# The edge-source rows of a four-layer graph network, turned from 13 iterations of two half passes into a stream of 49 groups

## The diff under test

`phase_source_rows` is written anew. It no longer uses `Pass` and `staggered`.

- The 49 groups run once each, as a stream like `Tail`'s: at step n (58 steps, no loop) x2 is made for group n, h2 for n-1, the update for n-2, norm 3 and x3 for n-3, norm 4 and fc1 for n-4, x0 and conv_lone for n-5, conv2 for n-6, the result for n-7, the scatter for n-8.
- ScalarE normalizes: twelve 128x128 activations per group, with the inverse deviation as scale and minus mean times it as bias; VectorE makes that bias tile (`nmr`). VectorE's gamma and beta are whole 128x512 operations.
- The rows of x1 and x2 (`r1`, `r2`) are no longer turned back from x1T and x2T. Each is computed a second time as a row product (`conv_lone` with the x0T tile held, `conv1` with the g1T tile held), and relu is taken on the way out of PSUM. x1T and x2T are never stored: VectorE makes g1 and g2 from PSUM in one operation, max with 0 and plus x0T. x0 is still turned.
- GpSimd keeps one of its two additions (c1+c2); c3+xs moves to VectorE. Indices are copied once for the whole stage, and GpSimd does not wait for its scatters to land; the buffers they read (`x3`, nine deep) are guarded where VectorE reuses them.
- SP loads c1, c2, c3 three groups ahead, and stores x2, r1, p, r0, r2 per group.

The core of the new code, per engine, at step n (waits that only guard the reuse of a buffer are cut):

```diff
+            def _(pool):
+                fetch(0)
+                for n in range(-1, STEPS):
+                    fetch(n + 2)
+                    m = n + 1
...
+                        nc.gpsimd.tensor_tensor(at(c1, CR, m), at(c1, CR, m), at(c2, CR, m), ALU.add).then_inc(a_made, 1)
+                    place(n - 8)
...
+            def _(v):
...
+                        nc.vector.tensor_tensor(at(xs, SR, m), at(xs, SR, m), at(c3, CR, m), ALU.add).then_inc(b_made, 1)
...
+                        nc.vector.tensor_tensor(at(X, XR, m), at(xs, SR, m), at(c1, CR, m), ALU.add).then_inc(x2_made, 1)
...
+                        statistics(0, m, X[:, m % XR, :, :])
+                    m = n - 6
...
+                        nc.vector.scalar_tensor_tensor(out=at(g2T, 2, m), in0=ps["C2"][:, :], scalar=0.0, in1=at(x0T, 3, m),
+                                                       op0=ALU.max, op1=ALU.add).then_inc(g2_made, 1)
+                    m = n - 7
...
+                        nc.vector.tensor_tensor(o, ps["O"][:, :], o, ALU.add).then_inc(o_made, 1)
+                    m = n - 3
...
+                        nc.vector.tensor_tensor(x3[:, m % X3R, :, :], X[:, m % XR, :, :], slots(w["beta"]), ALU.add).then_inc(xb_made, 1)
+                        v.wait_ge(yn_made, m + 1)
+                        nc.vector.tensor_tensor(yn[:, m % 2, :, :], yn[:, m % 2, :, :], slots(w["gamma"]), ALU.mult).then_inc(gy_made, 1)
+                    m = n - 5
...
+                        nc.vector.scalar_tensor_tensor(out=at(g1T, 2, m), in0=ps["C1"][:, :], scalar=0.0, in1=at(x0T, 3, m),
+                                                       op0=ALU.max, op1=ALU.add).then_inc(g1_made, 1)
...
+                        nc.vector.tensor_tensor(at(x3, X3R, m), at(yn, 2, m), at(x3, X3R, m), ALU.add).then_inc(x3_made, 1)
...
+                        nc.vector.tensor_tensor(at(y, 3, m), ps["Y"][:, :], at(h2, HR, m), ALU.add).then_inc(y_made, 1)
...
+            def _(act):
...
+                def normed(i, m, out_, rows_, func, made):
+                    act.wait_ge(inverted[i], m + 1)
+                    for j in range(S):
+                        last = nc.scalar.activation(out_[:, j, :], rows_[:, j, :], func, bias=nmr[:, i, m % MV, j, :], scale=std[:, i, m % MV, j, :])
...
+            def _(pe):
...
+                    m = n - 6
+                    if inside(m):
+                        pe.wait_ge(g2_made, m + 1)
+                        pe.wait_ge(uT_made, min(m + 5, NG))
+                        columns("conv2", at(g2T, 2, m), "U", c3_done)
+                        product(g1T[:, m % 2, :, :], "conv1", "C2", r2_done)
+                    m = n - 4
+                    if inside(m):
+                        pe.wait_ge(h3_made, m + 1)
+                        pe.wait_ge(h2T_made, min(m + 4, NG))
+                        turn(m, h3[:, m % 2, :, :], "T", h3_turned)
...
+                    m = n - 5
+                    if inside(m):
+                        pe.wait_ge(g1_made, m + 1)
+                        after(pe, r2_made, m, 1)
+                        columns("conv1", at(g1T, 2, m), "C2", c2_done)
+                        product(x0T[:, m % 3, :, :], "conv_lone", "C1", r1_done)
```

More of the change, by code:

```diff
@@ new lines, in store @@
+                def store(table, t, k, made, out_, m):
+                    if inside(m):
+                        sp.wait_ge(made, m + 1)
+                        sp.dma_start(rows_of(table, m), t[:, m % k, :, :]).then_inc(out_[m % k], 16)
+                for m in range(CR):
+                    load(m)
+                for n in range(STEPS):
+                    store(net.XHX[N + EP:N + 2 * EP, :], X, XR, x2_made, x2_out, n)
+                    load(n + CR)
+                    store(net.GT[1][EP:2 * EP, :], r1, OUT, r1_made, r1_out, n - 6)
+                    store(net.PS, p, OUT, p_made, p_out, n - 2)
+                    store(net.GT[0][EP:2 * EP, :], r0, OUT, r0_made, r0_out, n - 5)
+                    store(net.GT[2][EP:2 * EP, :], r2, OUT, r2_made, r2_out, n - 6)
@@ L2177, in _ @@
+                for outs in (x2_out, p_out, r0_out, r1_out, r2_out):
+                    for k in range(len(outs)):
+                        sp.wait_ge(outs[k], 16 * len(range(k, NG, len(outs))))
             @block.vector
             def _(v):
-                add = lambda dst, a, b: nc.vector.tensor_tensor(flat(dst), a, b, ALU.add)
-                def output(part):
-                    if part is None:
-                        return
-                    it, groups = groups_of(c, part)
-                    for g in groups:
-                        v.wait_ge(places["free"][g // c.per], at_value(c, it, g))
-                        v.wait_ge(c.sem["o_done"][g // c.per], at_value(c, it, g))
-                        add(f["o"][g], c.psB[g][:, :], flat(f["x2"][g])).then_inc(c.sem["o_made"][g // c.per], 1)
@@ L2203, in _, with statistics @@
-                staggered(c, v, half)
+                def statistics(i, m, rows_):
+                    k = m % MV
+                    after(v, scaled[i], m, MV)
+                    for j in range(S):
+                        last = nc.vector.bn_stats(stats[:, i, k, j, :], rows_[:, j, :])
+                    last.then_inc(gathered[i], 1)
+                    v.wait_ge(gathered[i], m + 1)
+                    for j in range(S):
+                        last = nc.vector.bn_aggr(mv[:, i, k, j, :], stats[:, i, k, j, :])
+                    last.then_inc(taken[i], 1)
@@ L2225, in _, with root @@
-                staggered(c, act, half)
+                def root(i, m):
+                    if inside(m):
+                        k = m % MV
+                        act.wait_ge(taken[i], m + 1)
+                        nc.scalar.activation(std[:, i, k, :, 0], mv[:, i, k, :, 1], ACT.Sqrt, bias=net.eps[:, 0:1]).then_inc(rooted[i], 1)
+                def normed(i, m, out_, rows_, func, made):
+                    act.wait_ge(inverted[i], m + 1)
+                    for j in range(S):
+                        last = nc.scalar.activation(out_[:, j, :], rows_[:, j, :], func, bias=nmr[:, i, m % MV, j, :], scale=std[:, i, m % MV, j, :])
+                    last.then_inc(made, 1)
+                    act.wait_ge(made, m + 1)
+                    act.sem_inc(scaled[i], 1)
@@ new lines, in turn, with columns, bias @@
+                def turn(m, src_, out_, done):
+                    for j in range(S):
+                        last = nc.tensor.transpose(ps[out_][:, j * P:(j + 1) * P], src_[:, j, :], net.ident[:, :])
+                    last.then_inc(done, 1)
+                def columns(weight, rows_, out_, done):
+                    nc.tensor.matmul(ps[out_][:, :], w[weight][:, :], rows_, start=True, stop=True).then_inc(done, 1)
+                def bias(name, out_):
+                    nc.tensor.matmul(ps[out_][:, :], net.ones_b[:, :], net.parts[name][:, :, :].rearrange(FLAT), start=True, stop=False)
```

325 lines of the change are left out of this document (222 added, 103 removed).

## The computation

```
h = relu(layernorm(x)); x = x + GAT(h)        # two attention convolutions over the edges
h = relu(layernorm(x)); x = x + Light(h)      # h + three rounds of out[dst] += w * h[src]
h = relu(layernorm(x)); x = x + Message(h)    # messages = relu([h[src], h[dst], e] @ Wm1 + bm1) @ Wm2 + bm2
                                              # updates  = relu([h, sum of messages] @ Wu1 + bu1) @ Wu2 + bu2
                                              # result   = layernorm(h + updates) * gamma + beta
h = relu(layernorm(x)); x = x + GCN(h)        # x0 = relu(h @ fc1 + b); three rounds of
                                              # relu(g @ conv_i'), g = 0.9 * mean of neighbours + 0.1 * x0; then @ fc2 + b
```

## Baseline

| what | us |
|---|---|
| median of 3 runs | 6821.57 (6816.17 to 6831.55) |
| the profiled execution | 6840.86 |
| its span in the profile | 6839.2 |
| stage `source_rows`, 4075 to 5045: length | 970 |
| PE busy in it, at a mean granted clock of 0.82 | 582 |
| DVE busy in it | 632 |
| ACT busy in it | 396 |
| POOL busy in it | 650 |

### One profiled run, no edit

The page is one execution under the profiler, slowest core; times in us unless marked ns, Lnnn a source line. Parts: engine busy times, 40 slices in busy tenths (PEclk is TensorE's granted clock), DMA queues, the critical chain, the costliest instruction groups (busy, mean ns, idle before and its releaser), DMA issues. The chain is left out here.

```text
span 6839.2 us, 77401 instructions
## 1 busy us (share of the span) xinstructions
PE 3472.2 (51%) x17298; PEld 2376.9 (35%) x17298; DVE 4366.4 (64%) x16582; ACT 2792.9 (41%) x6612; POOL 3985.9 (58%) x3932
## 2 busy tenths in 40 slices
PE   1517776204510000177777765666669995444443
PEld 1415555204510000044444433444436663433232
DVE  7379996263473466699999976766646664544332
ACT  1927784102200011266667643444436664322110
POOL 1646644676566455463654536777757643766777
PEclk9759997656755555589989888888879997566666
DMA  2226665346311644332544433444424444755333
GB/s 65 77 75 192 201 196 181 95 55 167 121 44 30 105 154 154 119 115 96 112 109 101 111 98 135 152 149 144 147 76 141 135 126 157 241 172 173 123 123 103
DMA packets 513600, 866.84 MB, mean 127 GB/s; under 512 B 110119, under 2 KB 169876, under 8 KB 512108
## 3 DMA queue, kind: packets, MB, share of 16 engines
q1 hardware_dynamic: 396683, 668.83, 30.3%
q0 software_dynamic: 116576, 194.34, 12.5%
HBM read 415.76 MB, written 459.09 MB: 128 GB/s over the span
## 5 line engine op out<-in xcount | busy, mean ns | idle before, releaser
L2738 POOL DMA_INDIRECT gcn_ring<-GT,gcn_index x588 | 589.9, 1003 | 199.1 <-issue 171.3
L1578 POOL DMA_INDIRECT light_ring<-C,light_s_u x392 | 393.5, 1004 | 313.9 <-DVE light_acc L1621 206.5
L2839 DVE SCALAR_TENSOR_TENSOR gcn_acc<-gcn_acc,cont,gcn_ring 128x128 f32<-128x128 f32 x588 | 204.3, 348 | 567.6 <-DMA gcn_ring<-GT,gcn_index 566.5
L2921 PE MATMUL gcn_psA<-ident,gcn_h 128*128 128x128 f32 x588 | 152.2, 409 | 605.7 <-DVE gcn_h L2842 605.3
L2888 ACT ACTIVATE gcn_hT<-gcn_psA 128x512 f32<-128x512 f32 x147 | 87.9, 598 | 702.9 <-PE gcn_psA L2921 702.7
L1421 ACT ACTIVATE tail_h<-tail_x,tail_nmr,tail_std 128x128 f32<-128x128 f32 x784 | 320.6, 483 | 9.8 <-DVE tail_nmr L1352 9.8
L2921 PEld LDWEIGHTS gcn_psA<-ident,gcn_h 128*128 128x128 f32 x588 | 98.1, 204 | 644.4 <-DVE gcn_h L2842 644.4
L995 POOL DMA_INDIRECT out<-source_rows_o,source_out_places x208 | 243.6, 1171 | 96.4 <-issue 50.3
L476 POOL DMA_INDIRECT gat_rows<-T,src_u x196 | 185.7, 948 | 184.3 <-POOLq L1108 75.2
L979 POOL DMA_INDIRECT source_rows_xs<-XHX,xs_places x208 | 236.8, 1138 | 93.2 <-issue 51.4
L476 POOL DMA_INDIRECT got_s<-TAB,src_u x196 | 197.0, 1005 | 160.5 <-DMA got_s<-TAB,src_u 63.7
(11 more groups left out here) (589 smaller groups left out, 13621.5 us busy)
## 6 DMA issues: line engine op xcount, KB each, us to landing
T<-front_t SPq DMA_DIRECT2D x196, 272.0 KB
source_rows_c<-C SPq DMA_DIRECT2D x156, 256.0 KB
GT<-source_rows_r SPq DMA_DIRECT2D x156, 256.0 KB, 2.4
C<-light_acc SPq DMA_DIRECT2D x147, 256.0 KB
gcn_own<-GT SPq DMA_DIRECT2D x147, 256.0 KB
RC<-gcn_own SPq DMA_DIRECT2D x147, 256.0 KB
gat_rows_r<-RG SPq DMA_DIRECT2D x104, 264.0 KB
RG<-gat_rows SPq DMA_DIRECT2D x2, 12936.0 KB
```

The lines of the kernel that those rows point to most:

```text
L1578: nc.gpsimd.indirect_dma_start(out=ring[:, n % RING, j, :], out_offset=None, in_=tables[h], in_offset=bass.IndirectOffsetOnAxis(ap=index[: ...
L2738: nc.gpsimd.indirect_dma_start(out=ring[:, n % RING, j, :], out_offset=None, in_=net.GT[i], in_offset=bass.IndirectOffsetOnAxis(ap=index[: ...
L2839: nc.vector.scalar_tensor_tensor(out=acc[:, n % 2, j, :], in0=before, scalar=net.cont[:, c:c + 1], in1=ring[:, n % RING, j, :], op0=ALU.mu ...
L2921: ins = nc.tensor.transpose(psA[n % 2][:, j * P:(j + 1) * P], h[:, n % 2, j, :], net.ident[:, :])
```

## On the chip

New time over old: 0.9676, so faster.

The changed kernel takes **6601.12 us** (median of 4 runs, 6597.63 to 6613.96), the kernel before on the same chip 6825.47: a ratio of 0.9676, 95% interval 0.9658 to 0.9694, or 224 us less. The forecast was 6617, in a range of 6540 to 6705. The profiled execution takes 6613.96, its span 6612.3.

A forecast was written before the change was run, and what follows sets the result against it. Before, GpSimd and the TensorE-ScalarE-VectorE chain both bound; after, a TensorE-ScalarE loop of 13.4 us plus 0.5 for the clock. With 48 steps of 13.9, fill and drain, the stage ends 205 us earlier: 6617 us, range 6540 to 6705.

The forecast's parts named there:

- Speeding up one of the two alone would leave the other: Stage before: GpSimd full at 33.2 of 34.3 us a half, the chain through TensorE, ScalarE and VectorE not far below.
- the low end: GpSimd per step: eight indirect DMAs at the last stage's 10.35 us, plus an addition of 1.39, make 11.7 us.
- the 13.0: GpSimd per step, high end, taken: eight indirect DMAs at 1.455 us plus an addition of 1.39.
- GpSimd waiting one to two us a step: Sign that the forecast is right: GpSimd waits that long in each step of the stage.
- The loop: From h3's turn through TensorE's fc1 and ScalarE's x0T to the next h3: 10.96 + 0.31 + 2.16 = 13.4 us.
- The four copies: ScalarE's r1, p, r0 and r2, between x0T and h3: 0.54 us each, 2.16 us added to the loop.
- The clock: TensorE partly at 1.2 GHz costs 0 to 1.5 us a step, 0.5 taken; stage clock 0.85 to 0.95.
- The sum: Whole stage: first x0T at 4144.5, 48 steps of 13.9 us, then the drain; next stage starts 205 us earlier.
- the drain: From the last x0T to the next stage: 30.5 us less 5.2 for one group's four scatters, 25.3.
- One bound: Upper end of the forecast's own range: half of the steps at the slow loop, 15.4 us a step, 6689 us.
- Normalizing on ScalarE: A step's normalizing costs 4.9 us on ScalarE, which has room; 3.2 on VectorE would make that the bound at 14.7.
- The first rival: VectorE's operations reading two SBUF tiles keep GpSimd waiting and make it the bound: 15.7 us a step, 6704 us; 12%.

The follow-up runs named there:

- e5b_adds_later: The kernel before with indices copied once, landed scatters waited for a half later, and GpSimd's additions moved behind the gathers: 34.4 us a half, 6807 us, ratio 0.9988.
- e4b_extra_add: The changed kernel with one more GpSimd addition per step, into a tile nobody reads: 13.53 us a step, 6599 us, ratio 0.9682.
- e2_copies_late: The changed kernel with r0 and r2 put behind h3 on ScalarE: 12.24 us a step, 6544 us, ratio 0.9586.
- e7_filler: The changed kernel with eight unread products in TensorE's wait before the turn of h3: 12.98 us a step, 6565 us, ratio 0.9641.
- e6_yn_on_vector: The changed kernel with one of three normalizations (yn) moved from ScalarE to VectorE: 13.46 us a step, 6586 us, ratio 0.9672.
- e9_all: The changed kernel with r0, r2, x3T behind h3 on ScalarE, yn on VectorE, the turn of h2 earlier on TensorE: 11.96 us a step, 6518 us, ratio 0.9559.
- e1_fc1_first: The changed kernel with fc1 put before the row product of conv_lone on TensorE: 13.51 us a step, 6603 us, ratio 0.9678.
- e11_beta_earlier: e9_all with VectorE's addition of beta put before g2T and o: 11.77 us a step, 6507 us, ratio 0.9548.

## Review

### Why the prediction was right

- **Bound before.** "Speeding up one of the two alone would leave the other" is shown for GpSimd by e5b_adds_later. The other half, a shorter chain with GpSimd as before, was not run.
- **GpSimd.** 8 x (0.985 + 0.30) + 1.28 = 11.6 us a step; the low end (11.7) was right and the 13.0 I took too dear. It cost nothing, as GpSimd isn't the bound (e4b_extra_add); but the sign that hung on it, GpSimd waiting one to two us a step, came out at 3.0.
- **The loop.** Forecast 13.4 at full clock, measured 13.1. From the turn of h3 to fc1 it is 3.10 us, as summed (4503.40 - 4500.30, against 2.79 + 0.31). The four copies follow one another at 0.48 us, not 0.54 (4 x 0.06), and the way from x0T to the end of h3 is 8.9 us, not 9.1. That ScalarE's copies set the step is shown by e2_copies_late.
- **The clock.** Taken at 0.5 a step, 0.42 by 13.52 - 13.10 and 0.54 by e7_filler. The 0.5 was picked from a span of 0 to 1.5 with no sum behind it, so that it fits so well is in part luck. The mean granted clock of the stage, 0.91, is in the range given.
- **The sum.** Stage 205 us shorter by forecast, 223 measured: 48 x 0.38 = 18 from the step; the fill from the first GpSimd row to the first x0T is 52.7 us and not 58.4, the drain 30.8 and not 25.3, as the scatters of the last two groups go out back to back (nothing was saved of the 5.2 taken off) and the next stage starts 10.8 us behind the last of them, where it was 8.3. These two cancel, which is luck. One bound was summed a little high: half of the steps at 17.1 and half at 13.4 make 15.3 and not 15.4, so 6682 and not 6689; nothing hangs on it.
- **Normalizing on ScalarE.** The Trainium skill's rule ("ScalarE: Activation LUTs", "Rules for kernel authors") would put it on VectorE. One of three moved there won nothing clear of the noise by itself (e6_yn_on_vector), and in e9_all VectorE, which has it, is 96% busy. The rows were the better guide here.
- **What was missed.** The text calls the loop through fc1 the one loop. There were two within 0.2 us of each other, and the second, in TensorE's own order, would have been the bound had the first been more than 0.17 shorter. The sum didn't suffer, but two of my next expectations did (e1_fc1_first and e6_yn_on_vector). The first rival, VectorE keeping GpSimd waiting, cost nothing in the changed kernel: its transfers take 0.98 and 0.99 us on average, under the 1.14 and 1.17 of before, and in the middle of the stage no 128x512 operation of VectorE is stretched either (0.66 to 0.69). In e9_all and e11_beta_earlier, where GpSimd is full, some of its transfers (scatters 1.18, gathers 1.10 us) and VectorE's operations on SBUF are both longer; there the rival may be at work, and no run separates it.

### What to carry to other kernels

In a stream over in-order engines, look for loops from one engine's late operation to its next-step self, list all that pass through the same turn, and move off the path what lies on every one of them: copies that only feed a store go behind the operation that closes the loop. An engine that is full isn't yet the bound; relieve it alone and the chain beside it stays. A faster GpSimd also moves its additions in time, and where they land on VectorE's normalizations or additions of SBUF tiles both are paid for.
